# Receptance tokens mixed on VectorE, and PSUM banks chosen by group

## What was changed

The receptance's tokens are made like the keys: ScalarE copies them once, scaled by mu_r, and VectorE adds the previous tokens scaled by 1 - mu_r. TensorE then multiplies once, by the unscaled weight. A function for each PSUM use gives the bank by the group's number: the fronts of the first eight groups use banks 4 to 7 in place of 0 and 1, odd groups from 13 on use banks 3 and 2 in stage C, and from group 8 on receptance and value use banks 0 and 1. Half of the gates' transfers of groups 0 to 3 are issued from ScalarE's queue. The lists of all engines are new; TensorE's has 111 spare products instead of 142.

```diff
+    EARLY = 8
+    LATE_C = 13
+    LATE_D = 8
+    MORE = 4
...
+        def ctx_bank(g):
+            return 4 if g < EARLY else 1
+        def q_bank(g):
+            return 6 if g < EARLY else 0
+        def key_weights_bank(g):
+            return 7 if g < EARLY else 0
+        def gates_bank(g):
+            return 5 if g < EARLY else 1
+        def window_bank(g):
+            return 3 if g >= LATE_C and g % 2 else 5
+        def position_bank(g):
+            return 2 if g >= LATE_C and g % 2 else 6
+        def receptance_bank(g):
+            return 0 if g >= LATE_D else 7
+        def value_bank(g):
+            return 1 if g >= LATE_D else 7
...
-                for k in range(2):
+                for k in range(1 if g < MORE else 2):
...
+            def spread_more(g):
+                c, quad = CHAIN_OF[g], QUAD_OF[g].start
+                act.wait_ge(gate_cols_ready, g + 1)
+                if c >= 2:
+                    act.wait_ge(a_ready, c - 1)
+                for j in range(TPG):
+                    act.dma_start(gate_rows[c % 2][quad + 8 * j:quad + 8 * j + 8, 1, :],
+                                  gate_cols[g % 2][32 * j + NH:32 * j + 2 * NH, :]).then_inc(gate_rows_loaded[g % SLOTS], 16)
...
             def d_copies(g):
...
                 act.activation(x_k[:, :], bank[7], ACT.Copy, scale=mu[:, 1:2]).then_inc(x4_ready, 1)
                 if started(g):
                     act.wait_ge(r_in_psum, g)
-                act.copy(x_now[:, :], bank[7]).then_inc(x4_ready, 1)
-                act.copy(x_prev[:, :, 1:S], bank[7].rearrange("p (n s) -> p n s", s=S)[:, :, 0:S - 1]).then_inc(x4_ready, 1)
+                act.activation(x_r[:, :], bank[7], ACT.Copy, scale=mu[:, 0:1]).then_inc(x4_ready, 1)
...
             def d_mix(g):
-                dve.wait_ge(x4_ready, 3 * g + 3)
+                dve.wait_ge(x4_ready, 2 * g + 2)
...
+            def d_mix_r(g):
+                dve.wait_ge(x4_ready, 2 * g + 2)
+                dve.scalar_tensor_tensor(out=later(x_r[:, :]), in0=earlier(bank[7]), scalar=one_less_mu[:, 0:1], in1=later(x_r[:, :]),
+                                         op0=ALU.mult, op1=ALU.add).then_inc(x_r_ready, 1)
...
             def receptance(g):
-                wait_read_out(7)
-                pe.wait_ge(x4_ready, 3 * g + 3)
+                wait_read_out(receptance_bank(g))
+                pe.wait_ge(x_r_ready, g + 1)
                 for j in range(TPG):
                     tokens = slice(P * j, P * j + P)
-                    pe.matmul(bank[7][:, tokens], x_now[:, tokens], w_mix[:, 0, :], start=True, stop=False)
-                    last = pe.matmul(bank[7][:, tokens], x_prev[:, 2 * j:2 * j + 2, :], w_mix[:, 1, :], start=False, stop=True)
+                    last = pe.matmul(bank[receptance_bank(g)][:, tokens], x_r[:, tokens], w_r[:, :], start=True, stop=True)
                 last.then_inc(r_in_psum, 1)
-                read_out[7] = ((r_tanh_ready, g + 1),)
+                read_out[receptance_bank(g)] = ((r_tanh_ready, g + 1),)
```

More of the change, by code:

```diff
@@ L271, in xattn_ffn_two_layers, with gates_ps, gates_t_ps, v_mean_ps @@
         A_, B_, C_, D_ = range(4)
[L274 to L278, removed]
+        def ctx_bank(g):
[14 more added lines that the diff above has]
+            return 1 if g >= LATE_D else 7
+        def gates_ps(g):
+            return bank[gates_bank(g)][:, 0:P]
+        def gates_t_ps(g):
+            return bank[gates_bank(g)][:, P:2 * P]
+        def v_mean_ps(g):
+            return gates_t_ps(g).rearrange("p (j c) -> p j c", j=TPG)[:, :, 2 * NH:3 * NH]
         score_ps = [bank[k][:, :].rearrange("p (u j s) -> p u j s", u=2, j=TPG) for k in (0, 1)]
@@ L284, in xattn_ffn_two_layers, with win_ps, att_ps @@
         xq_ps = bank[4][:, :].bitcast(BF16)[:, 0:GC]
[L285 to L287 removed]
+        def win_ps(g):
+            return bank[window_bank(g)][:, 0:TPG * S].rearrange("p (j s) -> p j s", j=TPG)
+        def att_ps(g):
+            return bank[position_bank(g)][:, 0:TPG * S].rearrange("p (j s) -> p j s", j=TPG)
         def flat3(view):
@@ L592, in _ @@
[L592 to L596, removed]
@@ new lines, in _ @@
+            c_dist(8); a_add(12); b_clamp(11); v_center(14); b_rstd(12); b_magic(11); b_shifted(11); d_square(5)
+            c_rstd(10); c_weigh(8); d_add(4); h_scale(13); a_add(13); c_dist(9); b_clamp(12); b_magic(12)
+            b_shifted(12); d_rstd(7); b_rstd(13); c_rstd(11); d_square(6); d_add(5); d_rstd(8); b_clamp(13)
+            h_scale(14); a_add(14); c_dist(10); c_weigh(9); c_rstd(12); v_center(15); d_square(7); d_add(6)
+            b_rstd(14); b_magic(13); b_shifted(13); d_rstd(9); c_dist(11); c_weigh(10); d_add(7); b_clamp(14)
@@ L616, in _ @@
+            d_square(15); d_add(15)
         @block.scalar
@@ L664, in ctx_copy @@
                     act.wait_ge(head_scores_done, NH * (g - RING) + NH)
-                act.copy(ctx_t[g % RING][:, :], bank_ctx[:, :]).then_inc(ctx_t_ready, 1)
+                act.copy(ctx_t[g % RING][:, :], bank[ctx_bank(g)]).then_inc(ctx_t_ready, 1)
             def q_copy(g):
@@ L671, in q_copy @@
                     act.wait_ge(head_scores_done, NH * (g - RING) + NH)
-                act.copy(q_t[g % RING][:, :], bank_q[:, :]).then_inc(q_t_ready, 1)
+                act.copy(q_t[g % RING][:, :], bank[q_bank(g)]).then_inc(q_t_ready, 1)
             def gates_copy(g):
@@ L688, in kw_copy @@
                     act.wait_ge(win_scores_in_psum, g - KW_RING + 1)
-                act.copy(kw_all[:, g % KW_RING, :], bank_q[:, :]).then_inc(kw_ready, 1)
+                act.copy(kw_all[:, g % KW_RING, :], bank[key_weights_bank(g)]).then_inc(kw_ready, 1)
             def chain_exp(c):
@@ L773, in c_copy @@
                     act.wait_ge(win_scores_in_psum, g)
-                act.copy(c_t[:, :], bank[6][:, :]).then_inc(c_t_ready, 1)
+                act.copy(c_t[:, :], bank[position_bank(g)]).then_inc(c_t_ready, 1)
             def hid_tanh(g):
@@ L825, in att_copy @@
                     act.wait_ge(win_in_psum, g)
-                act.copy(att_t[:, :, :], att_ps).then_inc(att_t_ready, 1)
+                act.copy(att_t[:, :, :], att_ps(g)).then_inc(att_t_ready, 1)
             def d_norm(g):
@@ L946, in prepare_weights @@
                 dve.wait_ge(w_transposed, NW)
-                for n, share in enumerate((mu, one_less_mu)):
-                    then(dve.tensor_scalar(w_mix[:, n, :], weight_ps(WR), share[:, 0:1], None, ALU.mult))
+                then(dve.tensor_copy(w_r[:, :], weight_ps(WR)))
                 then(dve.tensor_scalar(w_rest[:, 0, :], weight_ps(WF), w_scale[:, 0:1], in_scale[:, 0:1],
@@ L1368, in _ @@
+            c_shift(15); d_mix(12); c_sum(14); d_mix_r(12); d_shift(13); d_gate(11); c_add(14); d_stats(14)
+            d_shift(14); c_pos(15); d_mix(13); d_mix_r(13); c_edges(15); c_max(15); c_ends(15); d_gate(12)
+            d_mix_r(14); c_sum(15); d_mix(14); d_gate(13); c_add(15); d_stats(15); d_shift(15); d_mix_r(15); d_mix(15)
+            d_gate(14); d_gate(15)
         @block.tensor
@@ L1566, in window_scores @@
                         tokens = slice(P * j + half.start, P * j + half.stop)
-                        last = pe.matmul(win_ps[half, j, :], c_t[:, tokens], kw_all[:, g % KW_RING, tokens], start=True, stop=True)
+                        last = pe.matmul(win_ps(g)[half, j, :], c_t[:, tokens], kw_all[:, g % KW_RING, tokens], start=True, stop=True)
                 last.then_inc(win_scores_in_psum, 1)
-                read_out[5] = ((scm_ready, g + 1),)
+                read_out[window_bank(g)] = ((scm_ready, g + 1),)
             def att_transposes(g):
-                wait_read_out(6)
+                wait_read_out(position_bank(g))
                 pe.wait_ge(pg_ready, g + 1)
@@ L1576, in att_transposes @@
                     for half in HALVES:
-                        last = pe.matmul(att_ps[half, j, :], pg[half, j, :], ident[half, half], start=True, stop=True)
+                        last = pe.matmul(att_ps(g)[half, j, :], pg[half, j, :], ident[half, half], start=True, stop=True)
                 last.then_inc(att_in_psum, 1)
-                read_out[6] = ((att_t_ready, g + 1),)
+                read_out[position_bank(g)] = ((att_t_ready, g + 1),)
             def window_sum(g):
-                wait_read_out(5)
+                wait_read_out(window_bank(g))
                 pe.wait_ge(att_t_ready, g + 1)
@@ L1586, in window_sum @@
                     for half in HALVES:
-                        last = pe.matmul(bank[5][half, P * j:P * j + P], att_t[half, j, :], ctx_all[half, g, j, :], start=True, stop=True)
+                        last = pe.matmul(bank[window_bank(g)][half, P * j:P * j + P], att_t[half, j, :], ctx_all[half, g, j, :], start=True, stop=True)
                 last.then_inc(win_in_psum, 1)
-                read_out[5] = ((stage_c_done, TPG * g + TPG),)
+                read_out[window_bank(g)] = ((stage_c_done, TPG * g + TPG),)
             def x4_transposes(g):
```

(77 more changed lines are left out.)

408 lines of the change are left out of this document (198 added, 210 removed).

## The program it belongs to

```python
x = x + xattn0(layernorm(x), ctx, ctx, ...)   # stage A: gated mLSTM heads (scores * decay, head norm)
x = x + ffn0(layernorm(x), ...)               # stage B: fp8-rounded tokens times a weight, plus a bias
x = x + xattn1(ctx, layernorm(x), ...)        # stage C: attention in a window around a predicted position
x = x + ffn1(layernorm(x), ...)               # stage D, below

def ffn1(x, W_r, W_k, W_v, mu_r, mu_k):
    x_prev = concat([zeros, x[:, :-1, :]])    # the token before, zero at the start of a sequence
    xr = mu_r * x + (1.0 - mu_r) * x_prev
    xk = mu_k * x + (1.0 - mu_k) * x_prev
    r = sigmoid(xr @ W_r.T)
    return r * (square(relu(xk @ W_k.T)) @ W_v.T)
```

## Where the time went without the edit

| | before |
|---|---|
| median of 3 runs (lowest to highest) | 401.48 us (400.6 to 406.06) |
| the profiled execution: time, span | 399.15 us, 397.4 us |
| TensorE busy (PE) | 359.1 us (90%) |
| VectorE busy (DVE) | 309.1 us (78%) |
| ScalarE busy (ACT) | 287.3 us (72%) |
| GpSimd busy (POOL) | 248.0 us (62%) |
| mean granted clock of TensorE | 0.942 |
| chain that ended last | PE 27%, issue 25%, POOL 18%, DVE 15%, ACT 11% |

### Profiler output for the unedited kernel

How to read it: one execution, slowest core, us unless ns; L and a number is a source line. 1 busy time by engine, 2 the same in 40 slices (tenths; PEclk the granted TensorE clock), 3 DMA queues, 4 the chain that set the end, 5 groups by cost and what they waited for, 6 DMA issues and landing times.

```text
span 397.4 us, 13354 instructions
## 1 busy us (share of the span) xinstructions
PE 359.1 (90%) x4596; PEld 252.6 (64%) x4596; DVE 309.1 (78%) x1311; ACT 287.3 (72%) x707; POOL 248.0 (62%) x354
## 2 busy tenths in 40 slices
PE   5698999788999999999799979799988999999984
PEld 2454554375756678767567767686766876676653
DVE  2668858878897999998999997968496897885530
ACT  0778356387787998989795767658587999979441
POOL 3257133768758777946766976667858568844342
PEclk9889999899989999989999969878599999999999
DMA  7900304030100200000011010001001000001010
GB/s 203 257 12 11 110 11 115 16 110 12 56 15 16 59 3 5 4 3 16 4 30 40 8 33 6 30 0 29 28 2 30 28 2 30 26 22 35 27 54 26
DMA packets 31782, 15.15 MB, mean 38 GB/s; under 512 B 4732, under 2 KB 31715, under 8 KB 31715
## 3 DMA queue, kind: packets, MB, share of 16 engines
q1 hardware_dynamic: 30048, 13.85, 12.8%
q10 hardware_dynamic: 1666, 0.45, 0.5%
HBM read 8.85 MB, written 4.19 MB: 33 GB/s over the span
## 4 chain that ended last, share of the span: by engine, by line
PE 27%; issue 25%; POOL 18%; DVE 15%; ACT 11%; ACTq 1%; DMA 1%; POOLq 1%; DVEq 0%
POOL h_s L526 2%; POOL x_all L585 2%; POOL rstd_b L475 2%; PE banks L1632 2%; PE banks L1498 2%; PE banks L1426 2%; PE banks L1603 2%; PE banks L1507 2%; POOL k_act L579 2%; PE banks L1587 2%; PE banks L1622 1%; ACT normed_a L657 1%; ACT normed_d L834 1%; PE banks L1612 1%; POOL v_aug L514 1%
## 5 line engine op out<-in xcount | busy, mean ns | idle before, releaser
L1632 PE MATMUL banks<-ident_bf 128*128 128x512 bf16 x142 | 42.5, 415 | 2.4 <-POOL ident_bf L402 2.4
L526 POOL TENSOR_TENSOR h_s<-h_n,head_scale 128x512 f32<-128x512 f32 x16 | 20.8, 1298 | 23.5 <-DVE h_n L1157 23.4
L766 ACT ACTIVATE normed_c<-x_all,shift_c,rstd_c 128x128 f32<-128x128 f32 x64 | 26.3, 484 | 8.1 <-DVE shift_c L1214 8.0
L585 POOL TENSOR_TENSOR x_all<-x_all,w_raw 128x512 f32<-128x512 f32 x16 | 20.3, 1269 | 17.0 <-DVE w_raw L1310 16.9
L743 ACT ACTIVATE normed_b<-x_all,shift_b,scale_b 128x128 f32<-128x128 f32 x64 | 26.3, 487 | 3.5 <-DVE shift_b L1179 3.3
L1445 PEld LDWEIGHTS banks<-q_t,ctx_t 32*64 32x64 f32 x1024 | 25.4, 132 | 4.9 <-issue 2.4
L1445 PE MATMUL banks<-q_t,ctx_t 32*64 32x64 f32 x1024 | 27.6, 223 | 0.8 <-ACT kw_all L689 0.7
L834 ACT ACTIVATE normed_d<-x_all,shift_d,rstd_d 128x128 f32<-128x128 f32 x64 | 26.3, 485 | 2.5 <-DVE shift_d L1295 2.5
L1612 PE MATMUL banks<-w_mix,x_now 128*128 128x128 f32 x128 | 26.8, 293 | 1.3 <-ACT k_relu L853 1.3
L657 ACT ACTIVATE normed_a<-x_all,shift_a,rstd_a 128x128 f32<-128x128 f32 x64 | 26.2, 485 | 1.3 <-DVE shift_a L984 1.3
L1613 PE MATMUL banks<-w_mix,x_prev 128*128 128x128 f32 x128 | 25.7, 284 | 0.0
(11 more groups left out here) (215 smaller groups left out, 1123.6 us busy)
## 6 DMA issues: line engine op xcount, KB each, us to landing
x_all<-in_x_dram SPq DMA_DIRECT2D x16, 256.0 KB, 3.9
ctx_all<-in_ctx_dram SPq DMA_DIRECT2D x16, 256.0 KB, 4.2
out_dram<-x_all SPq DMA_DIRECT2D x16, 256.0 KB, 2.3
gate_rows<-gate_cols SPq DMA_DIRECT2D x128, 2.0 KB
group_parts<-parts SPq DMA_DIRECT2D x48, 20.0 KB, 1.8
w_raw<-in_L_ffn_weight_fp_dram ACTq DMA_DIRECT2D x1, 64.0 KB
w_raw<-in_L_xattn_W_a_dram ACTq DMA_DIRECT2D x1, 64.0 KB
w_raw<-in_L_ffn_W_r_dram ACTq DMA_DIRECT2D x1, 64.0 KB
```

What stands on the lines that cost most here:

```text
L526: pool.tensor_tensor(h_s[:, :, :], h_n[:, :, :].rearrange("p (j h) d -> p j (h d)", h=NH), head_scale[:, :].unsqueeze(1).to_broadcast([P, ...
L585: pool.tensor_tensor(x_all[:, g, :, :], x_all[:, g, :, :], y.rearrange("p (j d) -> p j d", j=TPG), ALU.add)\
L766: act.activation(normed[C_][:, j, :], x_all[:, g, j, :], ACT.Identity, bias=shift[C_][:, j:j + 1], scale=rstd[C_][:, j:j + 1]).then_inc(no ...
L1632: pe.matmul(bank[b], ident_bf[:, :], ident_bf[:, :].unsqueeze(1).to_broadcast([P, TPG, P]), start=True, stop=True)
```

## On the chip

New time over old: 0.941, so faster.

The changed kernel takes 379.28 us (median of 4 runs, 378.38 to 380.56), beside 402.98 us for the kernel before (4 runs, 400.60 to 406.06). The ratio is 0.941 with a 95% interval of 0.933 to 0.949, so it is about 5.9% faster.

A forecast was written before the change was run, and what follows sets the result against it. The prediction took TensorE to set the pace where stage D runs, with VectorE close behind. Gains of 1, 5, 3 and 2 us summed to 11 us, giving 390 us, range 380 to 401.

The forecast's parts named there:

- TensorE sets the pace: Where stage D runs: TensorE bounds the kernel, busy 95.28 of 100 us from 130 to 230 us, VectorE close behind at 93.65.
- 1 us up to 230 us: From 130 to 230 us: three groups lose 4.8 us of second product, but VectorE is nearly full; gain 1 us.
- 5 us up to 320 us: From 230 to 320 us: VectorE has 20 us to spare, so half of six groups' 10.3 us of second product counts.
- 3 us in the last stretch: Last stretch: key's mix no longer waits for the third copy, receptance and value have banks of their own; gain 3 us.
- 2 us at the front: Front: banks no longer shared let a group's front begin earlier; estimated gain 2 us.
- the way to the other side: Added mixes, 11.7 us, fall on a full VectorE and the granted clock drops for longer: about 408 us; slower had chance 0.06.

## Afterwards

### Why the direction was right and the size was not

**The outcome's main cause is the new lists of the engines' steps, on banks that allow them.** The change's ratio to the kernel before is 0.941. With mix and banks but the old lists the kernel took 403.3 us beside 402.2 us before (ratio 1.001, 0.990 to 1.012). With the new lists and banks but the receptance as two products it took 375.6 us (0.937, 0.930 to 0.944). That run differs in its lists alone, with what stands in them, from the one with the new banks and two products on the old lists, 396.9 us (0.981, 0.969 to 0.993). With everything changed and only the order after 230 us put back, it took 395.2 us (0.994, 0.984 to 1.004). So the direction came out right by another way than the one that was counted.

**The step that failed is the first one: "TensorE sets the pace", by its busy share.** The prediction took 95.28 busy of 100 us from 130 to 230 us as TensorE's own limit, and counted the second receptance product, 25.7 us in all, towards a sum of 11 us: 1 us up to 230 us, 5 us up to 320 us, 3 us in the last stretch by shorter ways of a group, 2 us at the front. The first two terms are the mix, and the third is the mix with banks of their own for receptance and value. The mix alone, on the old lists, took 402.6 us (0.997, 0.991 to 1.003): 9 us of the sum measured as nothing, with the new banks (1.001) as without them. Taking the second product back under the new lists lost nothing either. Issuing the remaining product twice, 128 TensorE instructions more, took 380.3 us where the change took 379.3 us. TensorE's busy time could not be read as time that the end waits for. The Trainium skill (Perfetto Trace Analysis, Identifying the Most-Contended Engine) says that matmul busy time is not a good measure of how close TensorE is to its limit, and names the weight loads' busy share among those to use instead; before the change the weight loads were 252.6 us, 64% of the span, beside 90% for the matmuls.

**Where the products' time went.** Under the new lists TensorE is busy 335.0 us with two products and 332.6 us with one, 2.4 us less and not 25. Its clock was lower with fewer instructions: 0.973 with two products and 0.932 with one in the profiled executions, 0.946 to 0.977 and 0.932 to 0.943 over all runs of the two. At two levels, 2.4 and 1.2 GHz, a mean of 0.932 over 376.7 us is 2 x 0.068 x 376.7 = 51 us at the lower level, and 0.973 over 373.4 us is 20 us (estimates). A matmul of the keys has a mean of 712 ns with one receptance product and 656 ns with two. With the product issued twice the clock is 0.951 to 0.986 over four runs. The expectation that fewer products lower the clock, in the stretch from 230 to 320 us above all, stood in the prediction as the way to the other side, at about 408 us. Under the new lists the clock did fall with fewer products, but from 130 to 230 us (0.98 before, 0.85 after), while from 230 to 320 us it rose from 0.85 to 0.92, and the kernel with one product is not measurably slower than with two. On the old lists the mix left the clock where it was (a mean of 0.931 over its runs, 0.928 before).

**The new lists had no term in the sum.** They were read as housekeeping around the mix. They pay in two places. The front (transposes, gates and key weights ahead of stage A, with what else stands in the lists up to 130 us): with the new lists up to 130 us and the old order after it the kernel took 393.3 us (0.969, 0.955 to 0.983), so a gain at the front was right and its 2 us were too few. The order after that: at 230 us the profiles before and after show the same work done (VectorE 191.9 and 191.3 us, GpSimd 145.0 and 143.5 us), and what is left takes 167.4 us before and 146.7 us after. With the old order after 230 us behind the new lists it takes 161.2 us, so 14.5 us hang on the list after 230 us (its order, and 18 spare products that only the old one has, some 6 us of TensorE's time). What changes is idle time on all engines at once: in that stretch VectorE idles 161.2 - 120.9 = 40.3 us with the old order and 146.7 - 119.5 = 27.2 us with the new, ScalarE 46.6 and 30.5 us, GpSimd 57.5 and 43.4 us. One of the waits that shrank: ScalarE's wait for the key's product is 14.2 us with the old and 6.5 us with the new order.

**The clock has a part in this, too.** With the old order after 230 us TensorE has idled 4.3 of 30 us by 260 us (2.2 with the new order), and from 260 to 300 us it is granted 0.79 (0.89). From 230 us to the end the lower level lasts 2 x 0.10 x 161.2 = 32 us with the old order and 2 x 0.05 x 146.7 = 15 us with the new one. If all of it were on the way to the end, the 17 us more would cost half of that, some 9 of the 14.5 us; this is an upper bound, estimated from the windows. The Trainium skill says (TensorE: Matmul & The Clock Gate, What's actually happening) that the clock's default state is throttled and activity releases it; the traces agree in direction (lower after 230 us where TensorE idled more), but no run sets the clock by itself.

**What stays open.** The shares of the lists don't add up: the new front with the old order after 130 us gives 0.969, the old front with the new order 0.986, the new lists with the old order after 230 us 0.994, all new 0.941. By the medians of all runs these are 0.972, 0.981, 0.976 and 0.941, which comes nearer to adding up; how much of the gain the order after 230 us holds lies between more than half and nearly all. A seam, where one order passes into the other, can cost waits of its own; in one run a store ahead of transfers cost VectorE 9.6 us. So front and rest each have a part, but how large each is on its own is not settled, nor which single steps of the order matter. The new lists also have fewer spare products (111 instead of 142) and issue half of the first gates' transfers from ScalarE; no run parts these from the order. That 128 real products more cost nothing measurable speaks against the spares as the cause, but doesn't rule out a part. Under the new lists it isn't told apart whether the lower clock took back what the mix freed or the products were never on the way to the end: that one product more costs nothing fits both. On the old lists it was not the clock, which stayed; there the added mix on VectorE, 11.7 us, or products that the end never waited for remain. The banks alone, on the old lists, gave 0.981 (0.969 to 0.993); the new lists without the new banks weren't tried, since TensorE and ScalarE would wait for each other.

### What to carry to other kernels

On a kernel whose engines work through fixed lists, an engine's busy share of 90% doesn't say that it sets the end: ask how much work the other engines do in the same stretch and what their idle time waits for, and give a new order a term of its own in the sum. To find the stretch in which a change pays, add up the busy time of every engine up to the same moment in both profiles; then try a splice of old and new order at that moment, and look for waits that the seam itself makes. Before counting work taken off TensorE, check that the granted clock stays where it was.

### What the runs showed of the hardware that was not expected

TensorE's busy time hardly follows its work here: two products and one differ by 128 instructions, but the busy time is 335.0 and 332.6 us, as the granted clock moved from 0.973 to 0.932; with the one product issued twice it is 340.9 us at 0.951. In the changed kernel one stretch stands out, from 210 to 230 us, after one in which TensorE idled 3.5 of 30 us (stretch, length; busy time and instructions of PE, PEld, DVE, ACT, POOL; PE clock, DMA share, GB/s):

```profile
180.00:210.00 30.00, 26.47 (x339) 18.34 (x340) 26.95 (x115) 20.58 (x53) 15.95 (x22) 0.89 0.11 29
210.00:230.00 20.00, 18.92 (x256) 14.27 (x255) 14.21 (x62) 11.52 (x30) 13.04 (x17) 0.57 0.03 8
230.00:250.00 20.00, 19.55 (x290) 15.67 (x290) 19.25 (x80) 16.95 (x42) 15.33 (x19) 1.00 0.06 16
```

TensorE is busy 18.92 of 20 us there, at a clock of 0.57, that is, mostly at the lower level; VectorE does 14.21 us of work, and 19.25 us in the next 20 us at full clock. From 215 to 225 us TensorE is busy 10.0 of 10 us at a clock of 0.50, the lower level. What waits there from 210 to 230 us (engine, line, releaser: us in total, times, longest):

```profile
DVE norm_n L1155 <- ACT abs_sum L791: 4.9, 1, 4.9
ACT h_sq L783 <- PE banks L1571: 4.2, 1, 4.2
```

ScalarE waits 4.2 us for TensorE's heads, and VectorE 4.9 us for ScalarE, which does the step it waits for right behind. A full busy row can thus be an engine at half speed that others wait for. The time of one kernel also scatters with the clock: two runs of the kernel before took 395.3 us at 0.945 and 407.2 us at 0.915.
